# A GRU state written as n + z(h - n), and rows of the adjacency stored at a pitch of 8704 bytes

## The edit

There are two parts. In DRAM, every 8192-byte partition row of the strips and of the slab loads gets 512 bytes of padding after it, which no transfer reads. In the tail, before, z'h and (z' - 1)n were made by VectorE and turned back with factors of 0.5 and -0.5; now n is turned back as ScalarE makes it, and z'(h - n) after it, both with a factor of 0.5 (z' is what `tz` holds, 2z - 1; what is left of h, half of it for each cell, lies in `base` as before). The update gate of cell n is made in two parts, in two PSUM banks.

```diff
+PITCH = STRIP + 128
-            sp.dma_start(ring[:, n % RING, :], a["rows"][n]).then_inc(s["strip"][n % RING], 16)
+            sp.dma_start(ring[:, n % RING, :], a["rows"][n, :, 0:STRIP]).then_inc(s["strip"][n % RING], 16)
-                sp.dma_start(slab[:, slot:slot + 2, :].rearrange("p e n -> p (e n)"), a["slab"][q]
+                sp.dma_start(slab[:, slot:slot + 2, :].rearrange("p e n -> p (e n)"), a["slab"][q, :, 0:2 * OWN]
...
-    SPREAD, RN, NN, TURNED = (5, 4), (6, 7), (5, 4), (3, 2)
+    SPREAD, RN, NN, ZN, TURNED = (5, 4), (6, 7), (5, 4), (0, 6), (3, 1)
...
-        act.wait_ge(s["node_z"], 2)
-        gate(self.tz, self.ZN, every, 1, 1).then_inc(s["update_n"], 1)
+        for sub in range(self.SUBS):
+            act.wait_ge(s["node_z"], 2 * (sub + 1))
+            gate(self.tz, self.ZN[sub], self.part(sub), 1, 1).then_inc(s["update_n"], 1)
...
         pe.wait_ge(s["reset_e"], 1)
-        self.own_part(self.ZN, 1, 1)
-        node(self.ZN, 1, slice(0, BANK), "node_z")
-
-        pe.wait_ge(s["kept_e"], 1)
+        self.own_part(self.ZN[0], 1, 1, self.part(0))
+        pe.wait_ge(s["reset_n"], 1)
+        self.own_part(self.ZN[1], 1, 1, self.part(1))
         for sub in range(self.SUBS):
-            turn_back(self.zh[:, 0, :], sub, "ident_half", first=True)
-        pe.wait_ge(s["state_e"], 1)
+            node(self.ZN[sub], 1, self.part(sub), "node_z")
+
+        pe.wait_ge(s["new_e"], 1)
         for sub in range(self.SUBS):
-            turn_back(self.nn[:, 0, :], sub, "ident_minus_half")
-        pe.wait_ge(s["kept_n"], 1)
+            turn_back(self.nn[:, 0, :], sub, first=True)
+        pe.wait_ge(s["gated_e"], 1)
         for sub in range(self.SUBS):
-            turn_back(self.zh[:, 1, :], sub, "ident_half")
+            turn_back(self.apart[:, 0, :], sub)
         for sub in range(self.SUBS):
-            pe.wait_ge(s["state_n"], sub + 1)
-            turn_back(self.nn[:, 1, :], sub, "ident_minus_half", end=True).then_inc(s["turned_back"], 1)
+            pe.wait_ge(s["new_n"], sub + 1)
+            turn_back(self.nn[:, 1, :], sub)
+        for sub in range(self.SUBS):
+            pe.wait_ge(s["gated_n"], sub + 1)
+            turn_back(self.apart[:, 1, :], sub, end=True).then_inc(s["turned_back"], 1)
...
-        def keep(cell, at, name):
-            nc.vector.tensor_tensor(out=self.zh[:, cell, at], in0=self.tz[:, cell, at], in1=b["htf"][:, at], op=ALU.mult
-        def state(cell, at, name):
-            n = self.nn[:, cell, at]
-            nc.vector.scalar_tensor_tensor(out=n, in0=self.tz[:, cell, at], scalar=1.0, in1=n, op0=ALU.subtract,
-                                           op1=ALU.mult).then_inc(s[name], 1)
+        def apart(cell, at, name):
+            nc.vector.tensor_tensor(out=self.apart[:, cell, at], in0=b["htf"][:, at], in1=self.nn[:, cell, at],
+                                    op=ALU.subtract).then_inc(s[name], 1)
+        def gated(cell, at, name):
+            d = self.apart[:, cell, at]
+            nc.vector.tensor_tensor(out=d, in0=self.tz[:, cell, at], in1=d, op=ALU.mult).then_inc(s[name], 1)
...
-        dve.wait_ge(s["update_e"], 1)
-        keep(0, every, "kept_e")
-        dve.wait_ge(s["new_e"], 1)
-        state(0, every, "state_e")
-        dve.wait_ge(s["update_n"], 1)
-        keep(1, every, "kept_n")
+        dve.wait_ge(s["new_e"], 1)
+        apart(0, every, "apart_e")
+        dve.wait_ge(s["update_e"], 1)
+        dve.wait_ge(s["apart_e"], 1)
+        gated(0, every, "gated_e")
+        dve.wait_ge(s["new_n"], 2)
+        apart(1, every, "apart_n")
+        dve.wait_ge(s["apart_n"], 1)
         for sub in range(self.SUBS):
-            dve.wait_ge(s["new_n"], sub + 1)
-            state(1, self.part(sub), "state_n")
+            dve.wait_ge(s["update_n"], sub + 1)
+            gated(1, self.part(sub), "gated_n")
...
-    shapes = dict(rows=[STRIPS, P, STRIP], slab=[PAIRS, P, 2 * OWN], ...
+    shapes = dict(rows=[STRIPS, P, PITCH], slab=[PAIRS, P, PITCH], ...
```

More of the change, by code:

```diff
@@ L263, in build_gnn @@
         b["xt"] = b["slab"][:, 19, 0:P]
-        b["htf"], b["ident_half"], b["ident_minus_half"] = b["ax"][:, 0:BANK], b["ax"][:, 4 * P:5 * P], b["ax"][:, 5 * P:6 * P]
+        b["htf"], b["ident_half"] = b["ax"][:, 0:BANK], b["ax"][:, 4 * P:5 * P]
         s = {n: sem(n) for n in (
@@ L465, in _ @@
                 pool.wait_ge(s["rows_turned"], plan.groups.index(None) + 1)
-                for name, factor in (("ident_half", 0.5), ("ident_minus_half", -0.5)):
-                    nc.gpsimd.tensor_scalar(b[name], b["ident"][:, :], factor, 0.0, ALU.mult, ALU.add).then_inc(s["factors_made"], 1)
+                nc.gpsimd.tensor_scalar(b["ident_half"], b["ident"][:, :], 0.5, 0.0, ALU.mult, ALU.add).then_inc(s["factors_made"], 1)
                 post.gpsimd_base(pool)
@@ L618, in _ @@
                 pe.wait_ge(s["xt_kept"], 1)
-                pe.wait_ge(s["factors_made"], 4)
+                pe.wait_ge(s["factors_made"], 3)
                 pe.wait_ge(s["flag_made"], 1)
@@ L778 @@
             "exponents_ready exps_ready probabilities_ready spread_ready scaled edge_r edge_n edge_z node_r node_n node_z "
-            "reset_e update_e reset_n update_n input_e new_e input_n new_n kept_e kept_n state_e state_n "
+            "reset_e update_e reset_n update_n input_e new_e input_n new_n apart_e apart_n gated_e gated_n "
             "base_ready turned_back rows_made halves_summed variance shifted rstd centred result stored chain")
-    RE, NE, ZE, SMALL, ZN = 0, 1, 2, 3, 0
-    SPREAD, RN, NN, TURNED = (5, 4), (6, 7), (5, 4), (3, 2)
+    RE, NE, ZE, SMALL = 0, 1, 2, 3
+    SPREAD, RN, NN, ZN, TURNED = (5, 4), (6, 7), (5, 4), (0, 6), (3, 1)
     SUBS = 2
@@ L790, in __init__ @@
         self.sums, self.weighed = slot(0), b["slab"][:, 1, 0:BANK]
-        self.tr, self.tz, self.nn, self.zh = cells(2), cells(3), cells(4), cells(18)
+        self.tr, self.tz, self.nn, self.apart = cells(2), cells(3), cells(4), cells(18)
         rows = b["slab"][:, 10, :].rearrange("p (w q h d) -> p w q h d", w=2, h=2, d=D)
@@ L898, in node, with turn_back @@
                    skip_group_check=True).then_inc(s[name], 1)
-        def turn_back(states, sub, factor, first=False, end=False):
+        def turn_back(states, sub, first=False, end=False):
             for q in self.turned(sub):
-                last = mm(ps[:, self.TURNED[sub], P * q:P * q + P], states[:, P * q:P * q + P], b[factor],
+                last = mm(ps[:, self.TURNED[sub], P * q:P * q + P], states[:, P * q:P * q + P], b["ident_half"],
                           start=first and q == 2 * sub, stop=end, skip_group_check=True)
@@ L988, in reset @@
             nc.vector.tensor_tensor(out=hn, in0=ps[:, bank, at], in1=hn, op=ALU.add).then_inc(s[name], 1)
-        def keep(cell, at, name):
-            nc.vector.tensor_tensor(out=self.zh[:, cell, at], in0=self.tz[:, cell, at], in1=b["htf"][:, at], op=ALU.mult
-                                    ).then_inc(s[name], 1)
-        def state(cell, at, name):
-            n = self.nn[:, cell, at]
-            nc.vector.scalar_tensor_tensor(out=n, in0=self.tz[:, cell, at], scalar=1.0, in1=n, op0=ALU.subtract,
-                                           op1=ALU.mult).then_inc(s[name], 1)
+        def apart(cell, at, name):
[4 more added lines that the diff above has]
+            nc.vector.tensor_tensor(out=d, in0=self.tz[:, cell, at], in1=d, op=ALU.mult).then_inc(s[name], 1)
         every = slice(0, BANK)
@@ L1514, in declare @@
 def declare(nc):
-    shapes = dict(rows=[STRIPS, P, STRIP], slab=[PAIRS, P, 2 * OWN], x=[X_PIECES, P, X_TILES * D], wT=[D, 2, D], a12=[D, 2], wie=[P, 2, 3, D],
+    shapes = dict(rows=[STRIPS, P, PITCH], slab=[PAIRS, P, PITCH], x=[X_PIECES, P, X_TILES * D], wT=[D, 2, D], a12=[D, 2], wie=[P, 2, 3, D],
                   whh=[P, 3, P], wihn=[D, 3, D], bias=[P, 2, 3], biasf=[P, 2, 2, 3], dnat=[P, OWN_T])
@@ L1550 @@
         others = np.concatenate([others[:, hi:], others[:, :hi]], axis=1)
-        strips = np.empty((STRIPS, P, STRIP), others.dtype)
+        strips = np.zeros((STRIPS, P, PITCH), others.dtype)
         at = 0
@@ L1555 @@
             block = others[P * first:P * (first + width)].T.reshape(4 * width, 16 // width, P, P * width)
-            strips[at:at + 4 * width] = block.swapaxes(1, 2).reshape(4 * width, P, STRIP)
+            strips[at:at + 4 * width, :, 0:STRIP] = block.swapaxes(1, 2).reshape(4 * width, P, STRIP)
             at += 4 * width
         own = np.concatenate([adj[lo:hi, hi:], adj[lo:hi, :hi]], axis=1).T
+        pairs = np.zeros((PAIRS, P, PITCH), own.dtype)
+        pairs[:, :, 0:2 * OWN] = own.reshape(PAIRS, 2, P, OWN).swapaxes(1, 2).reshape(PAIRS, P, 2 * OWN)
         of_core = dict(
-            shared, rows=strips, slab=lay(own.reshape(PAIRS, 2, P, OWN).swapaxes(1, 2).reshape(PAIRS, P, 2 * OWN)),
+            shared, rows=strips, slab=pairs,
```

## The program it belongs to

```python
x = layernorm(x + (F_CONST - B_CONST * x - R_CONST * sum(x * (adj @ x), axis=1)))   # -> h
A = adj - diag(adj)
node_support = concat([(A > 0) @ h, (A < 0) @ h], axis=1)
edge_output = gru_cell(node_support, h, ...)          # cell "e"
node_output = gru_cell(gat(h, A, A, W, a), h, ...)    # cell "n"; gat: masked softmax over each row, times A, times h @ W
out = layernorm(h + d * edge_output + d * node_output)            # d = diag(adj)

def gru_cell(x, h, ...):
    r = sigmoid(ir + hr); z = sigmoid(iz + hz); n = tanh(inn + r * hn)
    return (1.0 - z) * n + z * h
```

## Baseline

| | before |
|---|---|
| median of 3 runs | 861.18 us (854.61 to 861.78) |
| the profiled execution | 861.08 us |
| its span, slowest core (5) | 859.3 us |
| spans of the 8 cores | 846.4 to 859.3 us |
| PE busy | 679.6 us (79%) |
| DVE, ACT, POOL busy | 87.5, 159.8, 168.7 us |
| DRAM read by one core | 271.02 MB |
| mean rate over the span | 316 GB/s |
| last strip product starts, core 5 | 830.21 us |

### Its profile

The page is one execution under the profiler, slowest core; times in us unless marked ns, Lnnn a source line. Parts: engine busy times, 40 slices in busy tenths (PEclk is TensorE's granted clock), DMA queues, the critical chain, the costliest instruction groups (busy, mean ns, idle before and its releaser), DMA issues.

```text
span 859.3 us, 7189 instructions; the slowest of 8 cores (846.4 to 859.3 us)
## 1 busy us (share of the span) xinstructions
PE 679.6 (79%) x2816; PEld 241.4 (28%) x2816; DVE 87.5 (10%) x502; ACT 159.8 (19%) x229; POOL 168.7 (20%) x129
## 2 busy tenths in 40 slices
PE   3556588687877777697788889788888799888896
PEld 0111122222222222232222223232222242224663
DVE  1001001003001001000010010010010130101126
ACT  2000112121111111121121112121222024433322
POOL 2000002111111102002021121120031044433431
PEclk9889879889888888898999999999999899999999
DMA  9999999999999999999999999999999989999940
GB/s 275 331 334 315 334 333 321 333 337 333 340 331 334 338 301 332 336 338 338 333 333 337 336 321 336 329 332 335 329 330 322 322 273 337 336 338 338 333 156 15
DMA packets 39529, 271.83 MB, mean 316 GB/s; under 512 B 5824, under 2 KB 6208, under 8 KB 6720
## 3 DMA queue, kind: packets, MB, share of 16 engines
q1 hardware_dynamic: 38944, 271.17, 94.9%
q10 hardware_dynamic: 544, 0.13, 0.1%
HBM read 271.02 MB, written 0.26 MB: 316 GB/s over the span
## 4 chain that ended last, share of the span: by engine, by line
DMA 58%; PE 40%; SPq 1%; issue 0%; DVE 0%; POOLq 0%; POOL 0%; DVEq 0%
DMA ring<-in_rows 58%; PE ps L505 29%; PE ps L572 4%; PE ps L557 3%; PE ps L515 1%; PE ps L539 1%; PE ps L563 0%; PE ps L903 0%; PE ps L875 0%; PE ps L892 0%; SPq L328 0%; PE ps L897 0%; SPq L336 0%; PE ps L524 0%; PE ps L912 0%
## 5 line engine op out<-in xcount | busy, mean ns | idle before, releaser
L505 PE MATMUL ps<-ring,xh 128*64 128x512 f32 (+2 forms) x2048 | 509.9, 592 | 162.9 <-DMA ring<-in_rows 162.4
L505 PEld LDWEIGHTS ps<-ring,xh 128*64 128x64 f32 x2048 | 153.2, 144 | 477.2 <-issue 241.6
L449 POOL TENSOR_TENSOR cnt<-cnt,sgn 128x1024 bf16<-128x1024 bf16 x64 | 137.3, 2146 | 433.6 <-ACT sgn L359 386.4
L359 ACT ACTIVATE sgn<-slab 128x1024 fp32r<-128x1024 f32 x64 | 67.6, 1056 | 491.2 <-issue 415.1
L684 DVE SCALAR_TENSOR_TENSOR y<-ps,xh 128x64 f32<-128x64 f32 x63 | 10.4, 221 | 679.9 <-PE ps L515 625.8
L572 PE MATMUL ps<-slab,xh 128*128 128x512 f32 x160 | 79.2, 618 | 0.0
L362 ACT ACTIVATE junk<-sgn 128x1024 bf16<-128x1024 f32 x64 | 67.7, 1057 | 2.0
L539 PE MATMUL ps<-slab,xh 128*64 128x512 f32 x96 | 59.6, 756 | 8.4 <-DMA slab<-in_slab 8.4
L437 POOL TENSOR_SCALAR rs<-stats 128x4 f32<-128x4 f32 (+3 forms) x17 | 3.3, 196 | 230.4 <-DVE stats L699 225.0
L557 PE MATMUL ps<-sgn,parts 128*128 128x512 f32 x110 | 46.4, 508 | 0.0
L563 PE MATMUL ps<-slab,xh 128*64 128x512 f32 x92 | 44.4, 605 | 0.0
(11 more groups left out here) (122 smaller groups left out, 135.3 us busy)
## 6 DMA issues: line engine op xcount, KB each, us to landing
ring<-in_rows SPq DMA_DIRECT2D x224, 1024.0 KB, 14.9
slab<-in_slab SPq DMA_DIRECT2D x32, 1024.0 KB, 16.9
slab<-in_x SPq DMA_DIRECT2D x4, 512.0 KB, 17.0
wie<-in_wie SPq DMA_DIRECT2D x1, 192.0 KB, 15.2
whh<-in_whh SPq DMA_DIRECT2D x1, 192.0 KB, 14.8
out<-slab SPq DMA_DIRECT2D x2, 64.0 KB, 1.7
out<-slab ACTq DMA_DIRECT2D x2, 64.0 KB, 2.0
wihn<-in_wihn SPq DMA_DIRECT2D x1, 48.0 KB, 14.5
```

The costliest lines, as they stand in the source:

```text
L359: nc.scalar.activation(sgn[:, i % 2, :], slab[:, tile % SLAB, :], ACT.Sign).then_inc(s["sign_ready"], 1)
L449: nc.gpsimd.tensor_tensor(out=cnt[:, :], in0=cnt[:, :], in1=sgn[:, i % 2, :].bitcast(F32), op=ALU.add).then_inc(s["counted"], 1)
L505: ins = mm(acc(block_n)[HI if half else LO, :], xh[:, what, 0:D], ring[:, n % RING, at:at + width], start=first == (n, i), stop=end == (n, ...
```

## Expected

The prediction took the kernel to be bound by reading the matrix, with the DMA engines busy for 94.9% of the span. It summed 861 - 13 (stream) + 0 (tail) = 848 us, with a range of 830 to 866 us.

## On the chip

About level: a run takes 0.41% less time than it did.

| | before | after |
|---|---|---|
| median of 20 runs | 859.21 us | 856.25 us |
| range | 854.61 to 862.34 us | 852.64 to 857.18 us |
| ratio after / before | | 0.9959, 95% interval 0.9944 to 0.9973 |
| profiled execution, its span | 861.08 us, 859.3 us (core 5) | 854.54 us, 852.6 us (core 5; 852.7 us in its view by core) |
| mean rate of core 5, 20 to 780 us | 330 GB/s | 333 GB/s |

A forecast was written before the change was run, and what follows sets the result against it.

The forecast's parts named there:

- the gain of the stream: DMA stream of the matrix: at most 28 us to gain at 338 GB/s throughout; about half, 13 us, expected.
- The rival of a slower kernel: Matrix stream: padding breaks each contiguous megabyte into 128 pieces, stream at 320 GB/s takes 847 us, kernel 878 us; chance 0.17.
- The other rival: Matrix stream: packets' time comes from bytes and sharing between cores alone, so the kernel stays at 861 us; chance 0.36.
- The tail: After the last strip's product: change 0, between 0.4 us less and 0.5 us more, as TensorE sets the normalisation's start.

## Looking back

### Why the prediction was wrong

It forecast 848 us from 861, a gain of 13 us or 1.5%. Measured were 856.25 us against 859.21, 3 us or 0.4%. The time lay in the range that was given, the direction was right, the size was not. The range of 830 to 866 us held the time before as well, so to lie in it says little.

**The main cause of the measured outcome.** The stream of the matrix sets the time, and its rate is held by a limit that two neighbouring cores have in common. With the odd cores reading an eighth of each strip, core 0 moved 403 GB/s from 200 to 400 us, against 337 GB/s in the profile of the kernel before (335 to 339 GB/s over 20 to 780 us on the chip of that run, when all cores read all), and the kernel went from 847.33 to 726.81 us, on the same layout. With cores 4 to 7 reading so little instead, and both cores of each couple 0-1 and 2-3 reading all, cores 0 and 1 stayed at 334 and 335 GB/s, and the kernel took 862.76 us against 858.62. That neighbours share a limit does not by itself say that no layout can raise it; that padding hardly does is shown for three sizes, with ratios of 0.9966, 1.0 and 1.0002 for 512, 4096 and 8192 bytes. What gain there was is, in the main, the padding's: with 512 bytes of padding alone the ratio was 0.9966 (0.9952 to 0.998), with the new state alone 0.9995 (0.9982 to 1.0009), and with both 0.9959 (0.9944 to 0.9973).

**The step that failed** is the gain of the stream, "I expect about half, 13 us". The prediction saw full DMA engines move 320 GB/s in one stretch and 338 GB/s in another, inferred rightly that a packet's time depends on something outside the engine, and then took half of the distance to the best stretch as a gain that addresses could bring. The term measured 2.4 us between the means of the slowest core with the padding alone, not 13. Half was a guess that no row bore out. The two rows were 50 us long and of one core, and such stretches differ without any change of addresses: in the same execution of the kernel before, core 0 moved 338 GB/s where core 5 moved 320. After the change that stretch of core 5 had 336 GB/s, but its mean over 20 to 780 us rose only from 330 to 333 GB/s, and that of core 0 fell from 335 to 333. Rows that were there to be read told more: over that long window the eight cores before moved 330 to 335 GB/s, so the slowest at the rate of the fastest would save 760 x (1 - 330/335) = 11 us (an estimate), less than the 13 that were forecast. Those rates alone do not tell a limit of each core from one of the couple; the two runs with quiet cores do. The Trainium skill, HBM Reference, section Specifications (TRN2), says that the two cores of a domain share its bandwidth and puts it at about 716 GB/s. The measured 669 GB/s for two reading cores and 403 GB/s for one with a quiet neighbour agree with the sharing, and the sum stays below the page's figure.

**The rival of a slower kernel**, in which pieces instead of whole megabytes slow the stream to 320 GB/s and the kernel takes 878 us, did not come about: rows of 8704, 12288 and 16384 bytes gave ratios of 0.9966, 1.0 and 1.0002. The other rival, bytes and sharing alone and no change, was nearly the truth.

**The tail** was forecast at 0, and it is 0: from the last strip's product to the end core 5 takes 29.1 us in both profiles, and every other core 29.0 to 29.1 us. The reason given was right as well. TensorE works without a gap from the gate's products through the turns, and its work is what it was; VectorE's last states are ready 0.85 us earlier, and VectorE waits 0.86 us longer for TensorE (2.14 us against 1.28).

**What stays open** is why 512 bytes of padding bring 0.34% (0.2 to 0.5%) at all. Rows of 12288 and 16384 bytes, both multiples of 4096, bring nothing; 8704 is the only size tried that is not. That the start of a row within 4096 bytes matters is a guess from three sizes. With the padding alone the gain is mostly one of all cores (mean span 842.3 to 840.7 us), less, and less surely, a smaller lag of the slowest (0.8 us, uncertain by 0.4). The new state alone, whose tail is no shorter, still came out 1.0 us below the kernel before by the mean of the slowest core (uncertain by 0.4), so of the 2.4 us too a part may be chance. The Trainium skill, DMA: Bandwidth & Descriptors, section Latency and other measured facts, has a much larger effect of pitch, for rows 512 KiB to 8 MiB apart, and advises to pad such a pitch by a few KiB or to lay tiles out contiguously. The kernel before did the latter, and no run here has rows of a tile more than 16384 bytes apart, so none shows that effect.

### What to carry to other kernels

A DMA share of 1.00 tells that engines are occupied, not that they are the limit: here it stood beside 334 GB/s and beside 403 GB/s. Let the neighbouring core read less to find out whose limit it is. Here, with both neighbours reading contiguous rows of 8192 bytes, three ways to pad them were worth between nothing and 0.34%; reading fewer bytes on every core with the same result is the other way to a shorter stream, and it was not tried. In a tail, an operand that comes earlier is worth nothing as long as the engine that uses it has a queue of work ahead: look for its gap first.

### What was not expected of the hardware

- With the odd cores reading little, the 16 DMA engines of core 0 moved 403 to 409 GB/s in 8192-byte rows while its neighbour read 158, 117 and 67 GB/s in turn. On the slowest core the median time from issue to landing of a 1 MB strip was 10.8 us, against 14.9 us in the kernel before.
- Core 0's DMA share was 1.00 at 334 to 337 GB/s with its neighbour reading all, and 1.00 to 1.01 at 403 to 409 GB/s.
- Padding each 8192-byte row by 512 bytes gave 0.34% (0.2 to 0.5%) in time, by 4096 and by 8192 bytes nothing.
- The same kernel took 847.33 us on one chip and 858.62 us on another, 1.3% apart, three times what the change brings. Kernels that differ by so little are to be compared on the same chip.
